# Attention scores of a graph layer by one-hots laid along partitions, with the count blocks moved behind the messages

**Profile.** One profiled execution on the slowest core, in us unless ns is written; L12 is line 12 of the kernel. 1 busy time (PEld: TensorE's weight loads), 2 busy tenths in 40 slices (PEclk: granted clock), 3 DMA queues, 4 the chain that ended last, 5 costly groups with the idle time before them and its releaser, 6 DMA issues. The chain is left out here.

```text
span 6062.0 us, 73765 instructions
## 1 busy us (share of the span) xinstructions
PE 3689.4 (61%) x21633; PEld 2809.1 (46%) x21634; DVE 2233.0 (37%) x6244; ACT 525.1 (9%) x909; POOL 4040.2 (67%) x4168
## 2 busy tenths in 40 slices
PE   5776776777799968897354555534444443444444
PEld 3343343343588867776333433333333333333333
DVE  5566666566534346665111111211111112221221
ACT  2222122222100000001000000000000000000000
POOL 4655655565477755554777777677777767777776
PEclk7666666676689989999555555655555555555555
DMA  4222222222366656665222222222222222222221
GB/s 103 74 76 76 75 78 71 70 81 77 100 165 167 170 147 169 171 173 156 53 81 76 71 80 80 91 52 56 56 57 56 56 51 52 57 56 56 56 57 51
DMA packets 441812, 530.82 MB, mean 88 GB/s; under 512 B 131664, under 2 KB 356435, under 8 KB 441675
## 3 DMA queue, kind: packets, MB, share of 16 engines
q0 software_dynamic: 133920, 276.53, 18.2%
q1 hardware_dynamic: 229323, 130.58, 8.3%
q10 hardware_dynamic: 78432, 122.26, 5.7%
HBM read 405.95 MB, written 124.17 MB: 87 GB/s over the span
## 5 line engine op out<-in xcount | busy, mean ns | idle before, releaser
L708 POOL DMA_INDIRECT msgs<-table_rel,idx x1664 | 1575.0, 947 | 572.8 <-issue 572.5
L963 PE MATMUL bank<-wo,msgs 128*128 128x40 f32 x4992 | 1076.9, 393 | 1150.2 <-DMA msgs<-table_rel,idx 803.6
L963 PEld LDWEIGHTS bank<-wo,msgs 128*128 128x128 f32 x4992 | 1041.9, 309 | 1260.3 <-DMA msgs<-table_rel,idx 709.5
L708 POOL DMA_INDIRECT msgs<-table,idx x832 | 880.7, 1059 | 678.7 <-DMA idx<-src_i 381.2
L708 POOL DMA_INDIRECT msgs<-table_gin,idx x832 | 791.2, 951 | 478.6 <-issue 291.6
L708 POOL DMA_INDIRECT msgs<-table_basis,idx x832 | 788.7, 948 | 271.5 <-issue 270.0
L932 PE MATMUL bank<-late,link_third 128*128 128x490 bf16 x1664 | 641.5, 558 | 253.6 <-DVE late L1421 175.6
L961 PE MATMUL bank<-wo,msgs 128*128 128x80 f32 x1664 | 403.7, 429 | 545.8 <-DMA msgs<-table_basis,idx 375.5
L1446 DVE TENSOR_TENSOR acc<-acc,bank 128x40 f32 x624 | 122.8, 197 | 1487.0 <-PE bank L963 1438.9
L961 PEld LDWEIGHTS bank<-wo,msgs 128*128 128x128 f32 x1664 | 367.8, 329 | 582.3 <-DMA msgs<-table_basis,idx 348.2
L1005 PE MATMUL bank<-msgs,xs 128*128 128x160 bf16 x5148 | 460.4, 257 | 65.4 <-DMA msgs<-links 33.8
(11 more groups left out here) (231 smaller groups left out, 3297.4 us busy)
## 6 DMA issues: line engine op xcount, KB each, us to landing
links<-wo ACTq DMA_DIRECT2D x208, 245.0 KB, 2.2
msgs<-links SPq DMA_DIRECT2D x156, 320.0 KB
link_third<-links SPq DMA_DIRECT2D x104, 320.0 KB
msgs<-table_rel,idx POOLq DMA_INDIRECT x1664
table_rel<-stage ACTq DMA_DIRECT2D x50, 512.0 KB, 3.0
table_rel<-late ACTq DMA_DIRECT2D x48, 512.0 KB, 3.2
msgs<-links SPq DMA_DIRECT2D x52, 360.0 KB
msgs<-table,idx POOLq DMA_INDIRECT x832
```

The lines of the kernel that those rows point to most:

```text
L708: pool.indirect_dma_start(out=msgs[k][:, c, 0:width], out_offset=None, in_=tables[p], in_offset=bass.IndirectOffsetOnAxis(ap=idx[k][:, c:c ...
L963: m = pe.matmul(o[:, 0:W], msgs[k][:, c, 0:D], wo[k][:, 0, c, :], **st)
```

**Timings so far.**

| | before |
|---|---|
| time, median of 3 runs | 6075.48 us (6064.16 to 6079.3) |
| profiled execution, its own time | 6063.83 us |
| profiled execution, span | 6062.0 us |
| granted TensorE clock, mean over the span | 0.643 |
| TensorE matmul (PE) busy | 3689.4 us (61%) |
| VectorE (DVE) busy | 2233.0 us (37%) |
| GpSimd (POOL) busy | 4040.2 us (67%) |
| gathers of the attention pass (POOL, 832): busy, idle before | 880.7 us, 678.7 us |

**Task.**

```python
xt = x @ W
r = rel_emb[edge_type] @ W_r
a1, a2, a3 = jnp.split(a, 3)
att = jax.nn.leaky_relu(xt[src] @ a1 + r @ a2 + xt[dst] @ a3, negative_slope=0.2)
att = att - att.max()
att_exp = jnp.exp(att)
att_sum = jax.ops.segment_sum(att_exp, dst, num_segments=n)
att_norm = att_exp / (att_sum[dst] + 1e-10)
msg = att_norm[:, None] * xt[src]
out = jax.ops.segment_sum(msg, dst, num_segments=n)
```

**Patch.** The relation and destination terms of the score leave VectorE's wide one-hots. Lists of the relation types and of the places in the window, written to DRAM once at the start, are broadcast to 64 and 40 partitions for each half; one VectorE compare turns them into a one-hot that lies along the partitions, and 16 short matmuls (three columns, the bf16 parts of the terms) give the terms by edge, which VectorE adds up. Both count blocks of a half are now built after its messages: the first right behind them, the second at the start of the next half. SyncE fetches an index list when the buffer's previous gathers have landed, ahead of the matmuls that read them. The table of destination terms (13 matmuls of up to 512 columns, at the start) is only made in the rare branch of wide windows. The diff, cut to its core:

```diff
+                def side_turn(T, t, first, middle=None, links=True):
...
+                            sp.wait_ge(lists_out, 16 * 3)
+                            sp.wait_ge(v0, V0["base_i"])
+                            sp.wait_ge(s["setup"], sp.snap(needed * ((NSW + 1) * SETUP[p])))
+                            sp.sem_inc(waited, 1)
+                        if first:
+                            sp.wait_ge(s["chunk_done", k], t)
+                        else:
+                            before = sp.snap(T * (16 * QUAD))
+                            for q in range(GQ):
+                                sp.wait_ge(landed[k][q], before)
+                        sp.sem_inc(waited, 1)
+                        sp.dma_start(idx[k][:], rows[:, bass.ds(T * (2 * G) + k * G, G)]).then_inc(idx_ready[k], 16)
+                        if not first:
+                            sp.wait_ge(terms_made, sp.snap(T * 2 + (k - 1)))
+                            sp.sem_inc(waited, 1)
+                        edges = bass.ds(T * (2 * G * P) + k * G * P, G * P)
+                        sp.dma_start(side_in[k][0:64, :], type_list[0:1, edges].to_broadcast([64, G * P])).then_inc(side_loaded[k], 16)
+                        sp.dma_start(side_in[k][64:KINDS, :], place_list[0:1, edges].to_broadcast([W, G * P])).then_inc(side_loaded[k], 16)
+                        f = windows(sp, (T * 2 + k) * GQ, GQ)
+                        for q in range(GQ):
+                            sp.dma_start(terms[64:KINDS, k, q, :], node_terms[bass.ds(f[q], W), :]).then_inc(side_loaded[k], 16)
...
-                def turn(T, t, _, middle=None, links=True):
+                def turn(T, t, first, middle=None, links=True):
                     for k in range(2):
+                        if links and not (first and k == 0):
+                            store_links(2 * (1 - k) + 1, T if k else T - 1)
...
-                        if links:
-                            store_links(k, T)
+                        if links and p == GAT:
+                            store_links(2 * k, T)
...
-                def turn(T, t, _, middle=None, links=True):
-                    if middle:
-                        middle(0)
-                        middle(1)
+                def make_terms(k, T):
+
+                    pe.wait_ge(side_ready, pe.snap(T * 2 + (k + 1)))
+                    for c in range(G):
+                        m = pe.matmul(edge_terms[k][:, c, :], side_hot[k][:, c * P:(c + 1) * P], terms[:, k, c // QUAD, :], start=True, stop=True)
+                    m.then_inc(terms_made, 1)
...
+                def turn(T, t, first, middle=None, links=True):
                     for k in range(2):
                         building = p == GAT and links
                         if building:
-                            make_links(2 * k, (0, 1), T)
+                            make_terms(k, T)
+                            if not (first and k == 0):
+                                make_links(2 * (1 - k) + 1, range(QUAD), T if k else T - 1)
+                            if middle and k == 0:
+                                middle(0)
+                                middle(1)
                         if p == GAT:
 
                             pe.wait_ge(gmax_part, t * 2 + (k + 1))
...
-                                make_links(2 * k, (2, 3), T)
-                            if building and q == 2:
-                                make_links(2 * k + 1, (0, 1), T)
-                        if building:
-                            make_links(2 * k + 1, (2, 3), T)
...
+                        if building:
+                            make_links(2 * k, range(QUAD), T)
 
                 def gathered(T, k, r, landed_before):
 
...
+                def make_side(k, T):
+
+                    dve.wait_ge(side_loaded[k], dve.snap(T * (16 * 6) + 16 * 6))
+                    vec.tensor_scalar(side_hot[k], side_in[k], kind[0:KINDS, 0:1], None, ALU.is_equal).then_inc(side_ready, 1)
+
+                def side_turn(T, t, first, middle=None, links=True):
...
+                    if first:
+                        make_side(0, T)
+                    for k in range(2):
+                        cols = bass.ds(T * (2 * G) + k * G, G)
+                        hot = wo[k][:, 0, :, :]
+                        kb, Tb = (0, T) if k else (1, T - 1)
+                        later = k == 1 or not first
+
+                        dve.wait_ge(s["weights_ready", 1 - k], t + k)
+                        dve.sem_inc(waited, 1)
+                        for j in range(2):
+                            step(vec.tensor_tensor(gat_hot[j], iota_8, over_8(rel[:, half_cols(T, k, j)]), ALU.is_equal))
+                        if later:
+                            add_group(kb, Tb, t if k else t - 1)
+                            make_pos(2 * kb, (2, 3), Tb)
+                            make_pos(2 * kb + 1, range(QUAD), Tb)
+                        split_sources(k, T)
+                        make_low(2 * k, T)
+                        dve.wait_ge(terms_made, dve.snap(T * 2 + (k + 1)))
+                        dve.sem_inc(waited, 1)
+                        step(vec.tensor_reduce(s_q[:], edge_terms[k], AX.X, ALU.add))
+                        settle()
+                        step(vec.tensor_tensor(s_q[:], s_q[:], neg[:, cols], ALU.add))
+                        make_pos(2 * k, (0, 1), T)
+                        settle()
+                        if middle:
+                            middle(2 * k)
+                        dve.wait_ge(gathering, t * 2 + (k + 1))
+                        dve.sem_inc(waited, 1)
+                        for q in range(GQ):
+                            dve.wait_ge(landed[k][q], T * (16 * QUAD) + 16 * QUAD)
+                        step(vec.tensor_tensor(att[:, k, :], s_q[:], msgs[k][:, :, D], ALU.add))
+                        settle()
+                        step(vec.scalar_tensor_tensor(att[:, k, :], att[:, k, :], 0.2, att[:, k, :], ALU.mult, ALU.max))
+                        settle()
+                        vec.tensor_reduce(gm[:, k:k + 1], att[:, k, :], AX.X, ALU.max).then_inc(gmax_part, 1)
+                        if k == 0:
+                            make_side(1, T)
+                        elif not (isinstance(T, int) and T == NB - 1):
+                            make_side(0, T + 1)
+                        dve.wait_ge(gmax_t, t * 2 + (k + 1))
+                        vec.tensor_reduce(gx[0:1, k:k + 1], bank[7][0:1, 0:P], AX.X, ALU.max).then_inc(gmax_row, 1)
+                        dve.wait_ge(gmax_all, t * 2 + (k + 1))
+                        step(vec.tensor_tensor(Rmax[:, k:k + 1], Rmax[:, 1 - k:2 - k], bank[7][:, P:P + 1], ALU.max))
+                        settle()
+                        vec.tensor_scalar(nR[:, k:k + 1], Rmax[:, k:k + 1], -1.0, None, ALU.mult).then_inc(shift_ready, 1)
+                        vec.tensor_tensor(dR[:, k:k + 1], Rmax[:, 1 - k:2 - k], Rmax[:, k:k + 1], ALU.subtract).then_inc(shift_ready, 1)
+                        vec.tensor_tensor(rose[0:1, k:k + 1], Rmax[0:1, 1 - k:2 - k], Rmax[0:1, k:k + 1], ALU.is_lt).then_inc(shift_ready, 1)
+                        make_low(2 * k + 1, T)
+                        dve.wait_ge(exp_ready, t * 4 + (2 * k + 2))
+                        vec.tensor_tensor(hot[:, 0:8, :], gat_hot[0], over_8(ex[:, k, 0:8]), ALU.mult)
...
```

More of the change, by code:

```diff
@@ L127, in build @@
         links = dram("links", [NB * SQ, P, COLS], BF16)
+        type_list = dram("type_list", [1, NCH * P], F16)
+        place_list = dram("place_list", [1, NCH * P], F16)
+        node_terms = dram("node_terms", [NA, 3], BF16)
         h_parts = dram("h_parts", [P, TILES, 3 * D], BF16)
@@ L206, in build @@
         eps = sb("eps", [P, 1])
-        oh = work[:, 0:G * W].rearrange("p (g w) -> p g w", g=G)
+        oh = work[:, 0:G * W // 2].bitcast(BF16).rearrange("p (g w) -> p g w", g=G)
         tmp = wo[1][:, 1, 0:GH, :]
@@ L211, in build @@
         logit = work[:, G * W:G * W + G * LG].rearrange("p (g w) -> p g w", g=G)
-        GAT_PARTS = G * W + G * LG
-        assert GAT_PARTS + 4 * TURN <= WORK
+        KINDS = 64 + W
+        side = [work[0:KINDS, G * W // 2 + k * G * P // 2:G * W // 2 + (k + 1) * G * P // 2] for k in range(2)]
+        side_in = [t.bitcast(F16) for t in side]
+        side_hot = [t.bitcast(BF16) for t in side]
+        GAT_PARTS = max(G * W + G * LG, G * W // 2 + G * P)
+        assert GAT_PARTS + 4 * TURN <= WORK
+        terms = sb("terms", [KINDS, 2, GQ, 3], BF16)
+        type_terms = sb("type_terms", [64, 3], BF16)
+        type_rest = sb("type_rest", [64, 1])
+        kind = sb("kind", [P, 1])
+        node_split = work[:, GAT_PARTS + 4 * TURN:GAT_PARTS + 4 * TURN + (3 * TILES + 1) // 2].bitcast(BF16)[:, 0:3 * TILES].rearrange(
+            "p (t k) -> p t k", k=3)
+        assert GAT_PARTS + 4 * TURN + (3 * TILES + 1) // 2 <= WORK
+        node_rest = work[:, 2 * QUAD * P * 2 + 3 * QP:2 * QUAD * P * 2 + 3 * QP + TILES]
```

(118 more changed lines are left out.)

53 lines of the change are left out of this document (26 added, 27 removed).

**After the run.** Run time went up by 1.5%.

| | before | after |
|---|---|---|
| time, median | 6072.93 us (4 runs, 6064.16 to 6079.3) | 6161.69 us (4 runs, 6158.53 to 6165.02) |
| profiled execution: own time, span | 6063.83, 6062.0 us | 6158.53, 6156.7 us |
| first score of the attention pass at | 81.3 us | 101.5 us |
| from the first score to the last (51 steps) | 1494.8 us, 29.31 a step | 1562.8 us, 30.64 a step |
| from the last score to the end of the span | 4485.9 us | 4492.4 us |

The ratio after to before is 1.0147 (95% interval 1.013 to 1.0165): the change makes the kernel slower by about 89 us. By the two traces the spans differ by 94.7 us: 20.2 us in the start, 68.0 us in the steps of the attention pass, 6.5 us behind it. (A "step" is the time from the first instruction on the score of one half, L1727 before and L1905 after, to that of the next.)

What follows compares the result with a forecast made beforehand. The loop of VectorE and TensorE, not gathering, was taken as the limit: 17 + 5.5 + 2.5 = 25 us a half, above GpSimd's 21.4, against 29.0; some 205 us gained over 52 halves, 5870 us, range 5750 to 5985.

Steps and rivals of the forecast that it cites:

- 17 us of TensorE's work: Attention pass, each half: count, message and short matmuls plus denominator sums, 21 us at mean clock 0.65, become 17 at 0.8.
- the chain from landed messages to weights: Score part of each half, with TensorE nearly idle: claimed to add about 5.5 us.
- node tiles: Work on finished nodes, spread over the attention pass's halves: claimed to add some 2.5 us a half.
- a mean of 0.8: TensorE's mean clock in the attention pass, assumed to rise from 0.65 and cut 21 us a half to 17.
- one unbroken stretch, therefore a higher clock: TensorE's work in a half stands unbroken; inside a busy stretch the clock had risen from 0.50 to 0.88.
- The strongest way to slower: TensorE's half in series with the score chain, clock at 0.50: 32.5 us a half, ending near 6260 us; slower: 0.07.
- VectorE's saving: Score work in each half: about 5.5 us of VectorE taken out, about 1.2 us given back.
- The earlier index list: Fetching the list earlier takes the fetch out of GpSimd's wait, 7.6 us a half before the change.
- The start barely moves: Start of the kernel, before the attention pass: claimed almost no change in time, likewise the later passes.

**Why the prediction was wrong: the score came to stand behind the count blocks.**

The forecast was 5870 us, a gain of about 4 us in each of 52 halves; the kernel takes 6161.69 us, 89 us more than before.

**The main cause is the order of the count blocks.** It costs about the same three times over: the old kernel with only the count blocks (and the one-hots and stores that go with them) moved behind the messages took 6138.4 us beside 6068.3 (70 us more); the change with only the count blocks put back took 22 us more than the kernel before, the change itself 89 (67 us less without the new order); and with the count blocks' PSUM banks emptied one by one in both, the new order took 6009.4 us beside 5937.1 (72 us more). In a half of the old order VectorE could start the score 4.6 us after a message buffer was released, while most count matmuls had run between the message matmuls. In the new one both blocks, and VectorE's one-hots for them, come between: 13.6 us. Over all 51 steps from score to score this part grew by 9.5 us, from 7.5 to 17.0, while the message matmuls with their sums shortened by 7.1, from 16.3 to 9.2, and the way from the score to them by 1.1.

**The step that failed is the size of TensorE's idle time, and behind it the clock.** The forecast added 17 us of TensorE's work, about 5.5 us for the chain from landed messages to weights, in which TensorE is nearly idle, and 2.5 us for node tiles (the division by the sums and the layer norm of finished nodes): 25 us a half. Measured are 30.6 us. The matmuls that it counted as work took 18.9 us of them, 1.9 more than forecast; all the rest took 11.8 in place of 8.0. TensorE's idle time by itself was 8.6 us before and rose to 10.5. The forecast put two things at nothing. One is that VectorE finishes one-hots before it starts the score, while TensorE has nothing left to do: TensorE's wait for the largest score went from 23.4 to 214.1 us in 1450, to some 4.5 us a half. The other is that ScalarE has to empty the PSUM banks between two count blocks in a row: TensorE's waits for that went from 49.3 to 119.4 us, to 2.5 us a half. The count blocks' waits for their one-hots did go, 156.9 to 7.2 us, which is less than the two others grew.

**The clock rose, but not where the work was.** The forecast took a mean of 0.8 and 17 us of TensorE's work in a half. The mean in the pass went from 0.65 to 0.72, and all of TensorE's busy time from 20.7 to 20.2 us a step. The message matmuls come right after the idle time and ran at 0.50, 414 ns each in place of 353; the higher level came with the count blocks, which wait for other engines there, and went on while TensorE stood still. So the step "one unbroken stretch, therefore a higher clock" held only for the second part of the work, and the stretch was not unbroken.

**The strongest way to slower was named, and was half right.** It said that all of TensorE's work of a half would stand in series with the score, and gave 32.5 us a half at a clock of 0.50. The series came, at 30.6 us a half, without the low clock throughout.

**VectorE's saving was sized well and was worth nothing.** Forecast were 5.5 us less and 1.2 us more; its work fell by 4.2 us a step. But with the old order and the new scores the 51 steps took 1501.5 us beside 1494.8: the old score work lay in time in which VectorE waited for TensorE anyway. Its waits for the count matmuls and the sums grew by what it saved, from 372 to 567 us in 1450.

**The earlier index list was worth nothing visible.** The forecast counted it as a help. VectorE waited for landed messages once in the whole pass, before (7.5 us) as after (14.3 us), so the gathers had slack already, and GpSimd's 7.6 us a half were idle time behind a loop that was slower. No run undid it alone.

**"The start barely moves" was wrong by 20 us.** The first score came at 101.5 us in place of 81.3. About half of it is the first index list, which waits for a table of node terms to be written to DRAM: with that list fetched first the score came at 90.7 us. The time of the kernel moved by no more than the noise of the comparison, and what makes the other half is not shown. With the old order and the new scores, this start is most of the 22 us that remain.

What stays open: how the 70 us of the order split between the lower clock of the message matmuls and the score's place behind the blocks. Both come with the order, and no run parts them; with the PSUM banks emptied one by one in both orders, 33 us of the difference lie in TensorE's busy time and 36 in its idle time, so both seem to count. The order of TensorE's blocks and that of VectorE's one-hots also moved together in every run.

**What to carry to other kernels.**

In a loop that passes between two engines, work that is moved out of one stretch lands in another; add up the whole round, from score to score, and ask what each engine has left to do while the other works alone. An operation that an engine does while it waits can be removed without gain, and a wait can be worth more than its length where the clock falls behind it (133 us for 49.3 here), so try taking it away before moving work around it. Idle time of a producer, here the gathers, is no sign that the producer holds the loop up: look whether anybody waits for its data.

**What the runs showed of the hardware that was not expected.**

Letting TensorE wait for one PSUM bank at a time, and ScalarE empty all four before it stores, gained 133 us in the old order, 131 us in the new order with the old scores and 92 us in the change, where the waits for ScalarE had summed to 49.3, 142.5 and 119.4 us in 1450. Which of the two does it is not shown. In the old order the gain is 2.7 times the wait, and 90 of the 130 us by which the attention pass shortened are busy time of TensorE, for the same matmuls. There the mean count matmul went from 557 to 512 ns, the message matmul from 353 to 336 ns, and the granted clock in the pass from 0.65 to 0.69. In one half of the kernel before, a stand of 1.33 us in a stretch at 1.00 (2.4 GHz) was followed by 0.54 (close to 1.2 GHz); in a half with the banks emptied one by one the stand was gone and the clock stayed at 1.00. The Trainium skill, page "TensorE: Matmul & The Clock Gate", section "A second HAM failure mode: psum-queue depth-cycling", says that short idle times between groups of matmuls that go round the PSUM banks can make the clock swing between its levels, and that throughput suffers from it more than the single matmul shows; the trace of this half agrees with it, 1.00 before the stand and 0.54 behind it.
